# A decoder layer: values times probabilities in whole fp32, by 32 columns of the array, in place of three passes over split halves

### What is the reference?

```python
# x: (8, 100, 512); ctx_2048: (8, 361, 512); 16 heads of 32
x = x + self_attention(layernorm(x))            # causal, 100 keys
x = x + cross_attention(layernorm(x), ctx_2048) # 361 keys
x = x + moe(layernorm(x))                       # 8 experts, top 2, and a shared expert
# in either attention, for every head:
scores = einsum('bhqd,bhkd->bhqk', q, k) * scale
attn = softmax(scores, axis=-1)
out = einsum('bhqk,bhkd->bhqd', attn, v)        # values times probabilities
```

### What was edited?

Values and probabilities are kept whole, as fp32. For each chunk and head one fp32 matmul multiplies that head's 32 columns of values with its own 100 columns of probabilities, and writes partitions 32j to 32j + 31 and columns 0 to 99 of the bank of sums, so the four blocks lie one below the other and one instruction copies all of them out. The transposed probabilities have two buffers. The values are copied from PSUM by VectorE alone, and the low half of the transposed probabilities is no longer made; the ring's banks are freed by ScalarE's copy.

```diff
-        v = [sb(f"v_{h}", [128, 2, 3, D], F32R) for h in ("hi", "lo")]
+        v = sb("v", [128, 2, 3, D])
+        cursor[0] += size([128, 2, 3, D])
...
-        PT = [sb(f"probsT_{h}", [128, 3, 4 * T], F32R) for h in ("hi", "lo")]
+        PT = [sb(f"probsT_{i}", [128, 3, 4 * T]) for i in range(2)]
...
             def tail_high(n, chunks):            # ScalarE
-                    if n > 0:
-                        act.wait_ge(pv_ok, n)
-                    nc.scalar.activation(PT[0][0:kc, c, :], bank[4 + ci % 2][0:kc, 0:4 * T], ACT.Copy).then_inc(pt_hi, 1)
+                    if n > 1:
+                        act.wait_ge(pv_ok, n - 1)
+                    nc.scalar.activation(PT[n % 2][0:kc, c, :], bank[4 + ci % 2][0:kc, 0:4 * T], ACT.Copy).then_inc(pt_hi, 1)
...
             def heads_out(n):                    # ScalarE
-                for j in range(4):
-                    last = nc.scalar.activation(oT[32 * j:32 * j + 32, g, :], heads_bank(n)[32 * j:32 * j + 32, T * j:T * (j + 1)],
-                                                ACT.Identity, bias=bias[32 * j:32 * j + 32, g:g + 1])
-                last.then_inc(o_out, 1)
+                nc.scalar.activation(oT[:, g, :], heads_bank(n)[:, 0:T], ACT.Identity, bias=bias[:, g:g + 1]).then_inc(o_out, 1)
...
             def unit_low(u):                     # VectorE
+                if kind in ("V", "XV"):
+                    dve.wait_ge(unit_mm, i + 1)
...
+                    nc.vector.tensor_copy(dst[0], src).then_inc(unit_out, 1)
+                    return
...
-            def tail_low(n, chunks):
-                for c in chunks:
-                    ci = chunk(n, c)
-                    kc = T if n < NSELF else KEYS[c]
-                    dve.wait_ge(pt_hi, ci + 1)
-                    nc.vector.tensor_tensor(PT[1][0:kc, c, :], bank[4 + ci % 2][0:kc, 0:4 * T], PT[0][0:kc, c, :],
-                                            ALU.subtract).then_inc(pt_lo, 1)
...
+            def ring_free(i):                    # TensorE, before the transposes
+
+                if i >= 2 and ring[i - 2][0] == "rows":
+                    pe.wait_ge(pt_lo, ring[i - 2][1] + 1)
+                elif i >= 2:
+                    pe.wait_ge(pt_hi, i - 1)
...
             def values(n):                       # TensorE
-                steps = [(c, s, m) for c in range(nchunks(n)) for s, m in PASSES]
-                for i, (c, s, m) in enumerate(steps):
+                for c in range(nchunks(n)):
                     kc = T if n < NSELF else KEYS[c]
-                    if i % 3 == 0:
-                        pe.wait_ge(pt_lo, chunk(n, c) + 1)
-                    last = nc.tensor.matmul(heads_bank(n)[:, 0:4 * T], v[s][0:kc, buf, c0 + c, 128 * g:128 * (g + 1)],
-                                            PT[m][0:kc, c, :], start=i == 0, stop=i == len(steps) - 1)
+                    pe.wait_ge(pt_hi, chunk(n, c) + 1)
+                    for j in range(4):
+                        h = slice(128 * g + 32 * j, 128 * g + 32 * (j + 1))
+                        last = nc.tensor.matmul(heads_bank(n)[32 * j:32 * j + 32, 0:T], v[0:kc, buf, c0 + c, h],
+                                                PT[n % 2][0:kc, c, T * j:T * (j + 1)], start=c == 0,
+                                                stop=c == nchunks(n) - 1)
                 last.then_inc(pv_ok, 1)
```

More of the change, by code:

```diff
@@ L412, in decoder_layer @@
             ubank.append(k)
-        hi_units = [u for u in units if u[0] not in ("O", "XO")]
+        hi_units = [u for u in units if u[0] not in ("O", "XO", "V", "XV")]
         hi_at = {u: i for i, u in enumerate(hi_units)}
@@ L538, in unit_io @@
             if kind == "V":
-                return bk[0:T, :], [y[0:T, a % 2, b, :] for y in v], None
+                return bk[0:T, :], [v[0:T, a % 2, b, :]], None
             if kind == "XV":
-                return bk[0:KEYS[b], :], [y[0:KEYS[b], a % 2, b, :] for y in v], None
+                return bk[0:KEYS[b], :], [v[0:KEYS[b], a % 2, b, :]], None
         def xn_tile(i):
@@ L875, in unit_high @@
                 kind, a, b = u
-                if kind in ("O", "XO"):
+                if kind in ("O", "XO", "V", "XV"):
                     return
@@ L882, in unit_high @@
                     act.wait_ge(qk_stored[b // 4], 16 * 2 * a)
-                if kind == "V" and a >= 2:
-                    act.wait_ge(pv_ok, 8 * (a - 1))
                 if kind == "Q" and a < 2:
@@ L891, in unit_high @@
                     act.wait_ge(k_stored[b // 2], 16 * 2 * a)
-                if kind == "XV":
-                    act.wait_ge(pv_ok, NSELF + 4 * (a - 1) if a > 0 else 24)
                 if bias is None:
@@ L1150, in unit_low @@
                 src, dst, bias = unit_io(u)
+                if kind in ("V", "XV"):
+                    dve.wait_ge(unit_mm, i + 1)
+                    if kind == "V" and a >= 2:
+                        dve.wait_ge(pv_ok, 8 * (a - 1))
+                    if kind == "XV":
+                        dve.wait_ge(pv_ok, NSELF + 4 * (a - 1) if a > 0 else 24)
+                    nc.vector.tensor_copy(dst[0], src).then_inc(unit_out, 1)
+                    return
                 dve.wait_ge(unit_hi, hi_at[u] + 1)
@@ L1241, in _ @@
                         rowmax(n)
-                    if s > 0:
-                        tail_low(n - 1, range(nchunks(n - 1))[0:2])
                     if first == 0 and s in SECOND:
@@ L1257, in _ @@
                             rowmax(n + 1)
-                    if s > 0 and nchunks(n - 1) > 2:
-                        tail_low(n - 1, [2])
                     for u in ua:
@@ L1579, in transposes @@
                         pe.wait_ge(unit_out, second_slot)
-                    if ci >= 2:
-                        pe.wait_ge(pt_lo, ci - 1)
+                    ring_free(ci)
                     for j in range(4):
@@ L1593, in third_rows @@
                     pe.wait_ge(xn_ok, 2 * B + 1)
-                pe.wait_ge(pt_lo, i - 1)
+                ring_free(i)
                 for t in range(KD):
@@ L1644, in _ @@
                         pe.wait_ge(s_lo, KD)
-                        pe.wait_ge(pt_lo, ring_at[("rows", 3)] + 1)
+                        pe.wait_ge(pt_lo, 4)
                         shared_up_half(0, 0)
@@ L1677, in _ @@
             pe.wait_ge(route_c, 1)
-            pe.wait_ge(pt_lo, ring_at[("rows", B - 2)] + 1)
+            pe.wait_ge(pt_lo, B - 1)
             for out, c0, c1 in ((bank[2], 0, 4), (bank[3], 4, 7)):
@@ L1693, in _ @@
                 nc.tensor.transpose(bank[4][0:T, NE * b:NE * (b + 1)], lgT[:, T * b:T * (b + 1)], ident[0:NE, 0:NE])
-            pe.wait_ge(pt_lo, len(ring))
+            pe.wait_ge(pt_lo, B)
             product(bank[4][0:T, NE * (B - 1):NE * B], lambda h, t: fx[h][:, t, T * (B - 1):T * B],
```

### Where does the old version spend its time?

The page is one execution under the profiler, slowest core; times in us unless marked ns, Lnnn a source line. Parts: engine busy times, 40 slices in busy tenths (PEclk is TensorE's granted clock), DMA queues, the critical chain, the costliest instruction groups (busy, mean ns, idle before and its releaser), DMA issues.

```text
span 720.0 us, 11494 instructions
## 1 busy us (share of the span) xinstructions
PE 621.1 (86%) x3515; PEld 531.5 (74%) x3515; DVE 523.0 (73%) x1070; ACT 446.7 (62%) x1230; POOL 181.6 (25%) x183
## 2 busy tenths in 40 slices
PE   4769899968898786999999999998688889999990
PEld 4668888857896676888888888887576867777760
DVE  4856867778665566677787777777654879898855
ACT  3438878858565345666666666666552168888830
POOL 0220200145102843004040404010503043454420
PEclk9959999977899898999999999999779899999996
DMA  8856544375439285446464645554566612322337
GB/s 271 253 158 177 156 107 113 102 180 116 88 83 213 74 201 142 103 124 174 109 171 122 176 127 155 137 155 112 183 280 220 248 59 74 102 87 98 106 118 265
DMA packets 45590, 106.98 MB, mean 149 GB/s; under 512 B 13818, under 2 KB 16890, under 8 KB 44386
## 3 DMA queue, kind: packets, MB, share of 16 engines
q1 hardware_dynamic: 39342, 84.90, 42.3%
q0 software_dynamic: 5632, 20.62, 9.2%
q10 hardware_dynamic: 564, 0.82, 0.4%
HBM read 72.56 MB, written 33.75 MB: 148 GB/s over the span
## 4 chain that ended last, share of the span: by engine, by line
PE 52%; DVE 17%; ACT 9%; issue 9%; DMA 6%; POOL 2%; ACTq 2%; DVEq 1%; SPq 0%; POOLq 0%
PE bank L1497 21%; PE scores L1497 15%; PE bank L1614 7%; PE bank L1583 5%; DVE probs L1193 4%; ACT probs L916 4%; DVE rowmax L1174 3%; ACT oT L927 2%; DVE probsT_lo L1184 2%; DMA pk<-qk_scratch_lo 2%; ACTq L583 1%; PE scores L1570 1%; DVE x_res L1475 1%; POOL results_by_choice L832 1%; ACT probsT_hi L906 1%
## 5 line engine op out<-in xcount | busy, mean ns | idle before, releaser
L916 ACT ACTIVATE probs<-scores,negmax 100x100 f32<-100x100 f32 (+1 forms) x256 | 112.4, 455 | 19.7 <-DVE negmax L1177 16.9
L1184 DVE TENSOR_TENSOR probsT_lo<-bank,probsT_hi 128x400 fp32r<-128x400 f32 (+1 forms) x128 | 70.6, 570 | 29.6 <-ACT probsT_hi L906 28.8
L1193 DVE TENSOR_SCALAR probs<-probs,rowrec 100x100 f32<-100x100 f32 (+1 forms) x256 | 88.6, 409 | 2.3
L1583 PE MATMUL bank<-ident,probs 100*128 100x100 f32 (+2 forms) x512 | 65.8, 262 | 22.2 <-DVE probs L1193 16.0
L1583 PEld LDWEIGHTS bank<-ident,probs 100*128 100x128 f32 (+2 forms) x512 | 55.6, 152 | 32.7 <-DVE probs L1193 22.0
L906 ACT ACTIVATE probsT_hi<-bank 128x400 fp32r<-128x400 f32 (+1 forms) x128 | 61.1, 501 | 27.7 <-PE bank L1583 27.0
L1497 PE MATMUL bank<-cx,xwk 128*128 128x362 f32 x360 | 71.0, 349 | 2.6 <-issue 2.6
L1174 DVE TENSOR_REDUCE rowmax<-scores 100x4 f32<-100x400 f32 (+1 forms) x64 | 71.0, 1110 | 2.0 <-PE scores L1560 2.0
L1497 PE MATMUL bank<-xwv,cx 128*128 128x512 f32 (+1 forms) x264 | 66.6, 401 | 1.5 <-POOL cx L790 1.5
L1497 PEld LDWEIGHTS bank<-cx,xwk 128*128 128x128 f32 x360 | 63.2, 202 | 5.2 <-issue 4.9
L927 ACT ACTIVATE oT<-bank,xbv 32x100 f32<-32x100 f32 x128 | 42.9, 335 | 34.6 <-PE bank L1614 33.3
(11 more groups left out here) (297 smaller groups left out, 1649.1 us busy)
## 6 DMA issues: line engine op xcount, KB each, us to landing
kp<-k_scratch_hi SPq DMA_DIRECT2D x32, 362.0 KB, 5.2
raw<-in_w SPq DMA_DIRECT2D x8, 1024.0 KB, 9.2
stage<-in_ctx POOLq DMA_DIRECT2D x16, 362.0 KB, 4.0
k_scratch_hi<-knat SPq DMA_DIRECT2D x16, 362.0 KB, 2.5
k_scratch_lo<-knat SPq DMA_DIRECT2D x16, 362.0 KB, 3.2
kp<-k_scratch_lo SPq DMA_DIRECT2D x16, 362.0 KB, 6.6
raw<-in_w SPq DMA_DIRECT2D x8, 512.0 KB, 8.8
sums<-results_by_choice SPq DMA_DIRECT2D x8, 512.0 KB, 7.4
```

What stands on the lines that cost most here:

```text
L916: last = nc.scalar.activation(P[:, j, probs_col(n):probs_col(n) + src.shape[-1]], src, ACT.Exp, bias=nb[:, j:j + 1], scale=SCALE, accum_ou ...
L1184: nc.vector.tensor_tensor(PT[1][0:kc, c, :], bank[4 + ci % 2][0:kc, 0:4 * T], PT[0][0:kc, c, :], ALU.subtract).then_inc(pt_lo, 1)
L1193: last = nc.vector.tensor_scalar(P[:, j, c0:c0 + width], P[:, j, c0:c0 + width], rr[:, j:j + 1], None, ALU.mult)
L1583: last = nc.tensor.transpose(bank[4 + ci % 2][0:kc, T * j:T * (j + 1)], P[:, j, probs_col(n) + 128 * c:probs_col(n) + 128 * c + kc], ident ...
```

### How fast was the old version?

| | before |
|---|---|
| median of 3 runs | 716.74 us (716.31 to 719.8) |
| profiled execution | 722.26 us, span 720.0 us |
| TensorE matmul busy | 621.1 us (86%) |
| TensorE weight load busy | 531.5 us (74%) |
| VectorE busy | 523.0 us (73%) |
| ScalarE busy | 446.7 us (62%) |
| GpSimd busy | 181.6 us (25%) |
| chain that ended last | TensorE 52%, VectorE 17%, ScalarE 9%, issue 9%, DMA 6% |

### What was expected?

TensorE was taken as the fullest engine, with the product of values and probabilities on its path. 716.74 less 26 us from the product and 10 us of returned waits gave 681 us, range 652 to 712.

### What happened to the run time?

New time over old: 0.950, so faster.

| | before | changed |
|---|---|---|
| median | 718.27 us (4 runs, 716.31 to 721.17) | 681.86 us (4 runs, 679.08 to 687.29) |
| ratio to before | | 0.950, 95% interval 0.945 to 0.955 |
| profiled execution | 722.26 us, span 720.0 us | 679.08 us, span 677.2 us |
| TensorE matmul busy | 621.1 us | 587.1 us |
| VectorE busy | 523.0 us | 457.1 us |

The kernel is 5% faster, 36.4 us by the medians. The last two rows are read from the starts of the scores' matmuls (in the self attention, of the mask's matmul ahead of them) in the timelines of the profiled executions. The two profiled executions lie 43.2 us apart: 7.8 us of that in the self attention, 29.1 us in the cross attention, and 6.0 us behind the last scores (from 194.4 to 188.4 us to the end of the span), a part that no run looks at by itself.

The account below looks back on a forecast made before the run.

Parts of the forecast that it names:

- 26 us from the product: Product of values and probabilities, both attentions: four whole-fp32 matmuls a chunk save 0.20 us each, 26 us over 128 chunks.
- The price of a chunk: Four fp32 matmuls of 100 columns priced like fp32 transposes, eight in 0.69 us: 0.35 us a chunk, before 0.55.
- off the end nearly in full: The nine matmuls, 1.64 us, stand on a cross slot's path, so time taken from them shortens the kernel nearly in full.
- The reading that TensorE was full in the windows: TensorE is the fullest engine where stages change: 137.31 of 150 us in cross attention, 150.03 of 166 in self attention.
- 10 us from the relief of VectorE and ScalarE: Less work on both engines returns 10 us of the 22.2 us that TensorE's transposes waited, 16.0 of it for VectorE.
- most of this is off the path: VectorE's 70.6 us of subtractions and three of four ScalarE head copies go, mostly without shortening the kernel.
- The rival that was named: Product: four-fold streaming, blocks taking turns, 0.73 us a chunk, 23 us more, less 10 returned: 730 us; chance about 0.15.

### Why the time came out where it was forecast, and why two of the steps were wrong

**The main cause.** Two limits of nearly the same length lay on each slot of the cross attention, and the change takes work from both. One is TensorE's work, 8.5 us in a plain slot, of which the product of values and probabilities was 1.64 us. In the chain of waits of the kernel before, it fills a slot without a gap (start us, us; the product's nine matmuls, 1.64 us from 310.68, stand where the dots are):

```profile
304.60 0.91 PE bank L1583 x8
305.50 2.01 PE bank L1497 x12
307.51 0.36 PE bank L1583 x4
307.88 2.80 PE bank L1497 x12
...
312.32 0.65 PE scores L1570 x4
```

The other is a loop through all three engines: transposes, copy out, VectorE's low halves, row maximum, exponentials, normalising, which is about 7.9 us long: a plain slot took so long when the product alone was shortened. With the new matmuls alone the kernel took 711.06 us (ratio 0.990); with all the rest of the change (VectorE's low halves gone, ScalarE's copies of the heads one in place of four, a second buffer, values copied by VectorE alone) and TensorE's time as before it took 704.81 us (0.979); with both 681.86 us (0.950). The two alone give 1.0 and 2.1%, together 5.0%: about 2 points, 14 us, come only when both are there, each ratio being known to about half a point.

The profiled executions show where. The 24 slots in the middle of the cross attention took 216.6 us before, 214.2 with the matmuls alone, 211.1 with the rest alone and 199.4 with both: there 9 of the 17 us come only with both. Its first batch and its last three slots together took 78.9, 77.5, 68.1 and 66.9 us: there the rest alone gives nearly all. The self attention took 168.9, 163.9, 169.8 and 161.1 us: there the rest gives something only on top of the matmuls. A plain slot went from 7.9 us with the matmuls alone to only 7.75 with both, where a loop of transposes, a projection, copy out, exponentials and normalising is left.

**Right: the time and its direction.** 681 us was forecast, with 652 to 712, and 681.86 us measured. That the two figures lie so close is luck: two errors cancelled. Forecast were 26 us from the product and 10 from the relief of the other engines; counted in that order they gave 7 and 29.

**Wrong: 26 us from the product, nearly in full at the end.** The price of a chunk was taken from the fp32 transposes, 0.35 us; it measured 0.22 us, so TensorE was spared 0.33 us a chunk and not 0.20, by this 42 us for 128 chunks. But "off the end nearly in full" was the greater miss: alone, this gave 1%, about 7 us, and put on top of the rest of the change 23 us (704.81 to 681.86). The reading that TensorE was full in the windows was right (137 of 150 us), and so was the chain of that slot; a chain shows only the longest path, and the second one was only 0.6 us behind in plain slots.

**Wrong: 10 us from the relief of VectorE and ScalarE, "most of this is off the path".** The 10 us were taken from 22.2 us of waits without a reason for their size. With TensorE's time as before, the relief gave 2.1%, about 15 us; on top of the new matmuls it gave 4.0 points, about 29 us. VectorE's 70.6 us of subtractions were the larger part: putting them back into the changed kernel cost 19 us by the medians, ScalarE's four copies with the single buffer 11 us. And the place was wrong: TensorE's idle time before the transposes, from which the 10 us were to come, went from 22.2 to 20.6 us only. The gain came as shorter slots, not as less waiting there. With the subtractions put back ahead of the row maximum, the last three slots of the cross attention took 26.7 us in place of 21.8, and the 24 ahead of them 207.3 in place of 199.4.

**The rival that was named: each fp32 matmul streams its columns four times and the four blocks take turns.** Its first half holds. One fp32 matmul of 128 by 400 for a chunk took 0.67 us against 0.18 us for one of the three passes of before, 3.7 times. The Trainium skill, "FP8 and Floating Point Precision", TensorE Precision Notes, gives four passes for true FP32; the trace agrees nearly, with 3.7. Its second half fell: with 32 columns at a time the same product took 0.22 us, recorded as eight instructions of 100 columns. An estimate: a pass of before took 0.046 us for 100 columns, so eight instructions one after the other at that rate would take 0.36 us. That the blocks work side by side fits the 0.22 us; no run looks inside the array. The Trainium skill, "TensorEngine Tiling (Array Packing)", Key Properties, says that different tiles can execute in parallel; the trace agrees, with 0.22 against 0.67 us. And its time was too high: even with 0.67 us a chunk, 16 us more for 128 chunks, the kernel took 711.78 us, 7 us less than before, and not the forecast 730. The relief of the other engines had been counted at 10 us; by this sum, an estimate, it is worth 23, though this run had ScalarE's four copies back.

### What carries over to other kernels?

When the fullest engine is 90% busy, look for the loop just behind it before counting a saving in full: add up one slot's loop through all engines from the timeline (copy, subtraction, row maximum, exponentials, normalising) and compare it with the slot. Here 8.5 us of TensorE stood over a loop of 7.9 us, so a saving of 1.0 us on TensorE alone could give at most 0.6 us in a plain slot, and it gave less over the kernel. A change that simplifies the data (no halves, one copy in place of four) can be worth more by the work that it takes from the other engines than by the matmuls themselves: alone, the one gave about 15 us here and the other 7.

### What did the runs show of the hardware that was not expected?

With the loop in the lead, TensorE idles in pieces, and its granted clock was lower as well. Over the cross attention the kernel before with the new matmuls alone had 0.89, the changed kernel 0.94, and almost the same matmuls (1,950 and 1,948) kept TensorE busy for 250.9 and 237.0 us. One place in the timeline with the new matmuls alone, after idle pieces of 0.38, 0.40, 0.28 and 2.07 us:

```profile
324.25 0.91 PE L1583 MATMUL bank<-ident,probs 100*128 100x100 f32 x8 [2.07 <-DVE probs L1193]
324.94 3.33 PE L1497 MATMUL bank<-cx,xwk 128*128 128x362 f32 x12
```

and in that of the changed kernel, after 0.16, 0.21 and 2.06 us:

```profile
313.43 0.91 PE L1579 MATMUL bank<-ident,probs 100*128 100x100 f32 x8 [2.06 <-DVE probs L1187]
314.12 2.23 PE L1487 MATMUL bank<-cx,xwk 128*128 128x362 f32 x12
```

The same 12 matmuls took 3.33 us where the granted clock was 0.71 (324 to 328 us, a mean of its two levels, 1.2 and 2.4 GHz), and 2.23 us where it was 1.00 (313 to 317 us, 2.4 GHz throughout). From the start of these transposes to the next scores' start went 8.58 and 7.02 us: this is all of the 1.5 us by which that slot was longer with the matmuls alone. The whole stretch of the cross attention was 26 us longer (294 against 268): the matmuls were busy for 13.9 us more, and TensorE idle for 12.1 us more. No run holds the clock still, so how much of the loss is the clock's stays open.

Both 2 us waits are for VectorE's normalisation. In the changed kernel its four instructions took 1.36 us in most slots, and 3.26 us in the one before this wait, which ran beside GpSimd's splitting of the context (start us, us):

```profile
302.36 1.36 DVE L1187 TENSOR_SCALAR probs<-probs,rowrec 100x361 f32<-100x361 f32 x4
...
309.92 0.81 POOL L790 CAST cx<-stage 128x724 fp32r<-128x724 f32 x1
310.12 3.26 DVE L1187 TENSOR_SCALAR probs<-probs,rowrec 100x361 f32<-100x361 f32 x4
310.82 1.72 POOL L791 TENSOR_TENSOR cx<-stage,cx 128x724 fp32r<-128x724 f32 x1
```

It is so in all 32 slots of its cross attention: in the 23 in which no arithmetic of GpSimd ran beside them the four took 1.36 us, in the nine in which some did 1.66 to 3.64 us. That the two engines hinder each other is the reading that fits; no run takes GpSimd's work away to show it.
